# Wide attention: row sums of the exponentials over one block instead of two, with four more additions on VectorE

## The chip, the cores and the metric

The kernel runs on one core of a Trainium2 chip. The metric is the device time of one execution in microseconds. Five compute resources appear in the profile: TensorE (PE for its matmuls, PEld for its weight loads), VectorE (DVE), ScalarE (ACT), GpSimd (POOL) and SyncE (SP), which here only issues DMAs.

## What is computed

Eight layers of a small transformer run in one launch, in float32, on x of 8 batches x 512 rows x 128 columns. The change touches layer 3 alone, the wide attention with 32 heads of 32 columns:

```python
qkv = x @ w_qkv                       # x is layer-normed, w_qkv is 128 x 3072
q, k, v = heads(qkv)                  # 32 heads, DIM_HEAD = 32
dots = einsum('bhnd,bhmd->bhnm', q, k) * 32 ** -0.5
attn = softmax(dots, axis=-1)
out = einsum('bhnm,bhmd->bhnd', attn, v)
out = out.reshape(b, n, 1024) @ w_out + b_out
out = (out - mu) / sqrt(var + 1e-6) * ln_gamma + ln_beta
```

The other layers are a small attention (twice, 16 heads), a mixture of experts (twice), a linear attention and a SwiGLU (twice). They are not changed.

## The kernel before

`attend_wide` splits the work into 64 groups, NG = B * U: for each of 8 batches, U = 8 groups of HG = 4 heads. A loop over steps (`run`) works on five groups at a time, as a software pipeline written out by hand. In a step numbered (i, c), with c from 1 to 8 inside batch i, group n(k) = 8 i + c - k is in its stage k:

- Stage 0: q and k are projected on TensorE (`project_q`, `project_k`), split into a high part by ScalarE (`high`) and a low part by VectorE (`low`), and laid out as stacks q4 and k4 of 96 rows by DMAs on SP's queue (`load_q`, `load_k`, three DMAs of 256 KB each). `load_q` waits for q_lo_done, `load_k` for k_lo_done.
- Stage 1: `scores`, 16 matmuls of 128 x 512 (one for each head j and block of queries b), and a row maximum of each on VectorE (line 1303). They use three PSUM banks, so the scores three slots later wait for a maximum.
- Stage 2: the maxima are split (`high_tops` on ScalarE, `low_tops` on GpSimd), transposed (`turn_tops` on VectorE) and written as rows 96 and 97 of q4 by four small DMAs.
- Stage 3: `shifted_scores`, 16 matmuls whose rows 96 and 97 subtract the maxima (k4's two rows hold -1, written once by memsets at line 871); ScalarE takes the exponential of each (line 1182) into e; v is projected (`project_v`).
- Stage 4: `product` multiplies e with v. GpSimd adds the four blocks of keys in pairs (line 920: e[:, j, 0:2] + e[:, j, 2:4] into e_pair, one instruction per head of 128 x 1024). `sums` multiplies the two blocks of e_pair with ones, four heads side by side in the array. `turn_l` on VectorE takes the result.
- Stage 5: reciprocal, transpose back (`turn_r`), normalisation on GpSimd (`o_norm`, line 928), `project_out`.

Each engine's program goes through 16 slots (j, b), j and b from 0 to 3, and the order of its work is the order of the `if` lines in its `step`. TensorE's step begins with a wait for the stack loads of its scores. In slot (j, b) it does one scores matmul, one shifted one and then what the `if` lines add: q's projection in (0,0), half the product in (0,1), k's projection in (0,3), the other half in (1,1), v in (1,3), the output projection in (2,3), the row sums in (3,0). SP's order in a step is: q's three DMAs, the four row DMAs of the maxima, k's three DMAs. Some steps of a batch carry more on VectorE: c = 5 the bias, c = 6 the row statistics of y, c = 7 its scaling (followed by three additions on GpSimd, `sum_x`), c = 8 the statistics of x and the norm of the batch after the next one's input (`normalise`, line 206), which TensorE transposes at the end of that step.

Before the loop VectorE normalises the first batch, TensorE transposes it and projects the first three groups at once. GpSimd sets the constant rows of k4 at the start, and TensorE waits for those (set_up) before anything else. When the last q and k have been loaded, the remaining steps have no stage 0.

Of the kernel before, what the change touches and what calls it, by code (L numbers as in the profile page):

```python
# [20 lines left out]
ALU = mybir.AluOpType  # L21
# [8 lines left out]
TB = S // P  # L30
TILES = B * TB
HG = 4
# [741 lines left out]
def attend_wide(nc, g, name, scale, wide):  # L774
# [7 lines left out]
    NG = B * U  # L782
    RQ = 4
    W = U * P
    with Phase(nc, name) as ph:
# [12 lines left out]
        e_pair = ph.sb("e_pair", [P, HG, 2, S])  # L798
# [13 lines left out]
        set_up = ph.sem("set_up")  # L812
# [9 lines left out]
        sums_done, l_turned, recip_done, r_done, o_done, y_ready, y_added = (  # L822
            ph.sem(k) for k in ("sums_done", "l_turned", "recip_done", "r_done", "o_done", "y_ready", "y_added"))


# [18 lines left out]
        def goes_on(st):  # L844

            return st.has(0) and st.n(0) > FIRST
# [19 lines left out]
        with nc.Block() as block:  # L866
            @block.gpsimd
            def _(pool):

                for r in range(RQ):  # L870
                    pool.memset(k4[r][KROWS:KROWS + 2].bitcast(F32), -1.0).then_inc(set_up, 1)
# [107 lines left out]
            def _(pe):  # L979
                pe.wait_ge(set_up, RQ + 1)  # L980
                pe.wait_ge(wide.loaded, 16 * wide.LOADS)
# [80 lines left out]
                def sums(st):  # L1062
                    n = st.n(4)
                    if n < NG:
                        pe.wait_ge(pair_done, HG * n)

                    pe.wait_ge(o_copied, n)
                    blocks = 2 if n < NG else TB
                    for kb in range(blocks):
                        for j in range(HG):  # L1070
                            src = e_pair[:, j, kb, :] if n < NG else e[st.slot(4, 2)][:, j, kb, :]
                            ins = pe.matmul(g.ps[32 * j:32 * j + 32, PV_BANK, :], ones[:], src,  # L1072
                                            start=(kb == 0), stop=(kb == blocks - 1))
                    ins.then_inc(sums_done, 1)
# [14 lines left out]
                def step(st):  # L1089
                    if st.has(1):  # L1090
                        pe.wait_ge(loaded[st.slot(1, RQ)], 16 * 6 * st.use(1, RQ))
                    if st.has(3):
                        pe.wait_ge(row_loaded[st.slot(3, RQ)], 16 * 4 * st.use(3, RQ))
                    for j in range(HG):
                        for b in range(TB):
# [6 lines left out]
                            if (j, b) == (0, 1) and st.has(4):  # L1102
                                product(st.n(4), st.slot(4, 2), (0, 1))
                            if (j, b) == (0, 3) and goes_on(st):
                                project_k(st)
# [18 lines left out]
            def _(act):  # L1124
# [47 lines left out]
                def step(st):  # L1172
                    for j in range(HG):
                        for b in range(TB):
# [11 lines left out]
                            if (j, b) == (0, 1) and st.has(2):  # L1186
                                high_tops(st)
                            if (j, b) == (1, 0) and goes_on(st):
                                high(st, PROJ_BANK, k_ready, k_hi, 1.0, k_hi_done)
# [18 lines left out]
            def _(dve):  # L1208
# [7 lines left out]
                def recip(st):  # L1216
                    n = st.n(5)
                    dve.wait_ge(l_turned, n)
                    dve.reciprocal(r_tok[:], r_sb[:].rearrange("p (c b) -> p c b", b=32)[:, :, 0]
                                   ).then_inc(recip_done, 1)  # L1220

                def turn_r(st):
# [70 lines left out]
                def step(st):  # L1293
                    for j in range(HG):
                        for qb in range(TB):
# [15 lines left out]
                            if (j, qb) == (1, 0) and st.has(5):  # L1311
                                turn_r(st)
                            if (j, qb) == (1, 1) and goes_on(st):
                                low(st, PROJ_BANK, k_hi_done, k_hi, k_lo, 1.0, k_lo_done)
                            if (j, qb) == (2, 1) and next_batch(st):

                                dve.wait_ge(xp_ready, st.i + 1)
                                normalise(dve, g.x_all, g.mean_var, g.rstd, st.i + 2, xn, xn_done)
                            if (j, qb) == (3, 1) and st.c == 5 and st.has(5):
                                add_bias(st)  # L1320
# [1506 lines left out]
```

## Time and profile before

| | |
|---|---|
| Median of three runs | 3944.79 us (3940.9 to 3946.11) |
| Profiled execution, first to last instruction | 3937.9 us, mean granted TensorE clock 0.940 |
| Wide attention within it | 1184.4 to about 2445 us |
| TensorE matmuls, busy over the whole span | 3409.9 us (87%) |
| VectorE | 3005.3 us (76%) |
| ScalarE | 2470.1 us (63%) |
| GpSimd | 1247.9 us (32%) |

The profile is of one execution. Its times are in microseconds, durations of single instructions in nanoseconds where marked. An idle time in brackets stands before the instruction, with what released it. TensorE's matmul ends are modelled and its instructions are pipelined, so a busy TensorE is not one at its peak, and the start of a weight load (PEld) is often the sharper mark of when TensorE could go on.

### The profile page before, as it was taken

The numbers are of one execution on the slowest core, as the hardware profiler recorded it, in microseconds if no ns is written. First come the engines' busy times: TensorE is split into PE (matmuls) and PEld (weight loads), VectorE is DVE, ScalarE is ACT, GpSimd is POOL, SyncE is SP. The second block draws the span as 40 slices with busy tenths as digits, with TensorE's granted clock in tenths as the row PEclk, the third lists the DMA queues.
The fourth block names the chain that finished last, engine by engine and source line by source line (L and its number), as shares of the span: only waits on it lengthen the run. The fifth ranks groups of instructions, "written<-read, shape, count | busy, mean of one in ns | idle before, by whom it ended". The sixth has DMA issues, their size and how long they took to land. (4 is left out here: it accounts for less than half of the span.)

```text
span 3937.9 us, 57523 instructions
## 1 busy us (share of the span) xinstructions
PE 3409.9 (87%) x18424; PEld 2101.7 (53%) x18424; DVE 3005.3 (76%) x6990; ACT 2470.1 (63%) x4540; POOL 1247.9 (32%) x990
## 2 busy tenths in 40 slices
PE   6888888787976999999999997879799999968875
PEld 3555555565753555555555554657466666643433
DVE  7999999756875776777777774668778888759994
ACT  4888888645742555556556554457379999852325
POOL 1000000144532665665665664445400000030111
PEclk9999999988996999999999998889899999988877
DMA  4222212113336666666666661134332222210000
GB/s 138 54 46 53 52 34 31 32 45 102 138 133 81 87 88 86 84 87 89 82 88 89 85 86 21 50 111 138 116 107 48 37 40 48 31 36 0 1 1 22
DMA packets 206308, 265.33 MB, mean 67 GB/s; under 512 B 95749, under 2 KB 107334, under 8 KB 205883
## 3 DMA queue, kind: packets, MB, share of 16 engines
q1 hardware_dynamic: 196282, 240.66, 34.6%
q0 software_dynamic: 9728, 20.99, 1.6%
q8 instruction: 152, 2.49, 0.3%
q14 instruction: 146, 1.19, 0.1%
HBM read 102.77 MB, written 57.08 MB: 41 GB/s over the span
## 5 line engine op out<-in xcount | busy, mean ns | idle before, releaser
L1303 DVE TENSOR_REDUCE at_b_top<-ps 128x1 f32<-128x512 f32 x1024 | 661.8, 681 | 344.2 <-PE ps L1034 343.5
L1182 ACT ACTIVATE at_b_e<-ps 128x512 f32<-128x512 f32 x1024 | 581.9, 599 | 476.8 <-PE ps L1046 464.4
L649 ACT ACTIVATE at_a_e<-at_a_logits,at_a_neg_top 128x512 f32<-128x512 f32 x1024 | 656.2, 716 | 120.7 <-DVE at_a_neg_top L709 119.0
L920 POOL TENSOR_TENSOR at_b_e_pair<-at_b_e 128x1024 f32<-128x1024 f32 x252 | 594.3, 2378 | 398.3 <-PE ps L1072 395.6
L569 PE MATMUL ps<-at_a_in_k,at_a_in_q 96*128 96x512 f32 x1024 | 476.2, 490 | 144.4 <-DVE at_a_clipped L677 118.6
L1034 PE MATMUL ps<-at_b_k,at_b_q 96*128 96x512 f32 x1024 | 499.5, 493 | 32.6 <-DMA at_b_k<-at_b_k_hi 25.6
L1046 PE MATMUL ps<-at_b_q,at_b_k 98*128 98x512 f32 x1024 | 424.5, 418 | 16.0 <-ACT at_b_e L1182 14.8
L705 DVE CUSTOM_DVE_ANT_0 at_a_logits<-ps,at_a_in_strip 128x512 f32<-128x512 f32 x512 | 340.7, 689 | 84.0 <-PE ps L569 33.2
L569 PEld LDWEIGHTS ps<-at_a_in_k,at_a_in_q 96*128 96x128 f32 x1024 | 184.5, 190 | 356.9 <-DVE at_a_clipped L677 209.4
L514 POOL COPY at_a_v<-at_a_in_v_all 128x128 f32<-128x128 f32 x64 | 34.8, 549 | 1062.5 <-PE ps L592 1062.5
L677 DVE TENSOR_SCALAR at_a_clipped<-ps 128x512 f32<-128x512 f32 x512 | 352.7, 689 | 20.2 <-PE ps L569 19.1
L699 DVE CUSTOM_DVE_ANT_0 at_a_logits<-at_a_clipped,at_a_in_decay_strip 128x512 f32<-128x512 f32 x512 | 347.4, 683 | 0.0
L1034 PEld LDWEIGHTS ps<-at_b_k,at_b_q 96*128 96x128 f32 x1024 | 197.4, 193 | 265.1 <-issue 107.3
L2326 POOL DMA_INDIRECT y_slots<-moe_y_tok,moe_idx x176 | 217.7, 1237 | 245.9 <-DVE moe_y_tok L2598 205.1
L582 PE MATMUL ps<-ident,at_a_e 128*128 128x128 f32 x2048 | 288.3, 274 | 2.3 <-ACT at_a_in_eT_even L642 2.3
L582 PE MATMUL ps<-flip,at_a_e 128*128 128x128 f32 x2048 | 287.6, 273 | 0.2
L2482 ACT ACTIVATE moe_gate<-ps 128x512 f32<-128x512 f32 x240 | 143.5, 598 | 222.1 <-PE ps L2378 222.1
L1046 PEld LDWEIGHTS ps<-at_b_q,at_b_k 98*128 98x128 f32 x1024 | 194.5, 191 | 143.2 <-ACT at_b_e L1182 122.8
L582 PEld LDWEIGHTS ps<-ident,at_a_e 128*128 128x128 f32 x2048 | 248.7, 141 | 34.8 <-ACT at_a_e L649 2.5
L582 PEld LDWEIGHTS ps<-flip,at_a_e 128*128 128x128 f32 x2048 | 248.5, 141 | 32.6 <-issue 1.1
L1057 PE MATMUL ps<-at_b_e,at_b_v 128*32 128x512 f32 x2048 | 248.5, 604 | 1.7 <-ACT at_b_e L1182 1.7
L2612 DVE TENSOR_TENSOR moe_h<-moe_gate,ps 128x512 f32<-128x512 f32 x240 | 164.8, 687 | 109.9 <-ACT moe_gate L2482 106.5
(338 smaller groups left out, 6513.1 us busy)
## 6 DMA issues: line engine op xcount, KB each, us to landing
moe_stage<-in_moe_w SPq DMA_DIRECT2D x46, 768.0 KB, 4.2
at_b_q<-at_b_q_hi SPq DMA_DIRECT2D x124, 256.0 KB, 5.7
at_b_k<-at_b_k_hi SPq DMA_DIRECT2D x124, 256.0 KB, 7.3
at_b_q<-at_b_q_lo SPq DMA_DIRECT2D x62, 256.0 KB, 7.6
at_b_k<-at_b_k_lo SPq DMA_DIRECT2D x62, 256.0 KB, 8.0
slot_rows<-empty_slots SPq DMA_DIRECT2D x44, 288.0 KB, 5.4
moe_xg<-slot_rows SPq DMA_DIRECT2D x44, 288.0 KB, 4.5
at_a_in_q<-q_hi SPq DMA_DIRECT2D x128, 64.0 KB
```

The costliest lines, as they stand in the source:

```text
L569: pe.matmul(g.ps[:, S_BANK + qb % 2, :], q4[r][0:KROWS, j, qb * P:(qb + 1) * P], k4[r][0:KROWS, j, :], start=True, stop=True).then_inc(s_r ...
L582: ins = pe.transpose(bank, block, g.ident[:] if decay else g.flip[:])
L649: act.activation(e[:, j, qb, :], logits[:, j % 2, qb, :], ACT.Exp, bias=neg_top[:, j % 2, qb:qb + 1]).then_inc(exp_done, 1)
L677: dve.tensor_scalar(clipped[:, qb, :], g.ps[:, S_BANK + qb % 2, :], -CLAMP, CLAMP, ALU.max, ALU.min).then_inc(clip_done, 1)
L699: dve.tensor_tensor_reduce(logits[:, j % 2, qb, :], clipped[:, qb, :], decay_strip[:, cols], 1.0, -3e38, ALU.mult, ALU.max, top[:, j % 2, ...
L705: dve.tensor_tensor_reduce(logits[:, j % 2, qb, :], g.ps[:, S_BANK + qb % 2, :], strip[:, j, cols], 1.0, -3e38, ALU.add, ALU.max, top[:, j ...
L920: pool.tensor_tensor(e_pair[:, j, :, :], e[r][:, j, 0:2, :], e[r][:, j, 2:4, :], ALU.add).then_inc(pair_done, 1)
L1034: pe.matmul(g.ps[:, bank, :], q4[r][0:KROWS, j, qb * P:(qb + 1) * P], k4[r][0:KROWS, j, :], start=True, stop=True).then_inc(s_ready, 1)
L1046: pe.matmul(g.ps[:, shifted_bank(n, kb), :], k4[r][0:KROWS + 2, j, kb * P:(kb + 1) * P], q4[r][0:KROWS + 2, j, :], start=True, stop=True). ...
L1057: ins = pe.matmul(g.ps[32 * j:32 * j + 32, PV_BANK, :], v4[r][:, kb, 32 * j:32 * j + 32], e[r][:, j, kb, :], start=(kb == 0), stop=(kb == ...
L1182: act.activation(e[r][:, j, b, :], g.ps[:, shifted_bank(n, b), :], ACT.Exp).then_inc(exp_done, 1)
L1303: dve.tensor_reduce(top[:, t, j, qb:qb + 1], g.ps[:, bank, :], AX_X, ALU.max).then_inc(max_done, 1)
```

## The change

Six edits in `attend_wide`:

1. VectorE adds the two blocks of e_pair of each head into block 0 (`add_quad`), after a wait for GpSimd's pair of that head. The four additions stand in slots (0,1), (1,1), (1,3) and (2,0).
2. `sums` waits for the four additions (quad_done) and multiplies one block instead of two, in all groups but the last.
3. TensorE projects k in slot (0,2) instead of (0,3); ScalarE takes its high part in (0,3) instead of (1,0), VectorE its low part in (1,0) instead of (1,1).
4. GpSimd waits for the norm of the first batch (xn_done) before it sets the constant rows of k4.
5. TensorE's wait for set_up moves from its start to the step in which the first shifted scores are computed.
6. One semaphore more, quad_done.

```diff
+        quad_done = ph.sem("quad_done")
...
+                pool.wait_ge(xn_done, TB)
                 for r in range(RQ):
                     pool.memset(k4[r][KROWS:KROWS + 2].bitcast(F32), -1.0).then_inc(set_up, 1)
...
             def _(pe):
-                pe.wait_ge(set_up, RQ + 1)
                 pe.wait_ge(wide.loaded, 16 * wide.LOADS)
...
                 def sums(st):
                     n = st.n(4)
                     if n < NG:
-                        pe.wait_ge(pair_done, HG * n)
+                        pe.wait_ge(quad_done, HG * n)
 
                     pe.wait_ge(o_copied, n)
-                    blocks = 2 if n < NG else TB
+                    blocks = 1 if n < NG else TB
...
                     if st.has(3):
                         pe.wait_ge(row_loaded[st.slot(3, RQ)], 16 * 4 * st.use(3, RQ))
+                        if st.n(3) == 1:
+                            pe.wait_ge(set_up, RQ + 1)
...
-                            if (j, b) == (0, 3) and goes_on(st):
+                            if (j, b) == (0, 2) and goes_on(st):
                                 project_k(st)
...
-                            if (j, b) == (1, 0) and goes_on(st):
+                            if (j, b) == (0, 3) and goes_on(st):
                                 high(st, PROJ_BANK, k_ready, k_hi, 1.0, k_hi_done)
...
+                def add_quad(st, j):
+
+                    dve.wait_ge(pair_done, HG * (st.n(4) - 1) + j + 1)
+                    dve.tensor_tensor(e_pair[:, j, 0, :], e_pair[:, j, 0, :], e_pair[:, j, 1, :], ALU.add
+                                      ).then_inc(quad_done, 1)
...
-                            if (j, qb) == (1, 1) and goes_on(st):
+                            if (j, qb) == (1, 0) and goes_on(st):
                                 low(st, PROJ_BANK, k_hi_done, k_hi, k_lo, 1.0, k_lo_done)
...
+                            if (j, qb) == (0, 1) and st.has(4) and st.n(4) < NG:
+                                add_quad(st, 0)
+                            if (j, qb) == (1, 1) and st.has(4) and st.n(4) < NG:
+                                add_quad(st, 1)
+                            if (j, qb) == (1, 3) and st.has(4) and st.n(4) < NG:
+                                add_quad(st, 2)
+                            if (j, qb) == (2, 0) and st.has(4) and st.n(4) < NG:
+                                add_quad(st, 3)
```

In the slots (0,1) and (1,0) the new lines stand behind the reciprocal and `turn_r`.

## Rows read from the trace of the kernel before

**Rows 1.** Windows, 200 us: busy us by engine, clock, DMA share.

```profile
1500.00:1700.00 200.00, 195.64 (x1076) 101.53 (x1075) 144.63 (x266) 120.33 (x232) 125.01 (x73) 1.00 0.67 87
```

**Rows 2.** Timeline of one step: start us, duration us, engine, instruction, [idle before].

```profile
1668.18 0.19 PEld L1034 LDWEIGHTS ps<-at_b_k,at_b_q 96*128 96x128 f32 x1 [0.48 <-DMA at_b_k<-at_b_k_hi]
...
1670.65 0.68 DVE L1271 SCALAR_TENSOR_TENSOR at_b_q_lo<-ps,at_b_q_hi 128x512 fp32r<-128x512 f32 x1
...
1671.25 0.24 DVE L1219 RECIPROCAL at_b_r_tok<-at_b_r_sb 128x16 f32<-128x16 f32 x1
1671.26 4.72 POOL L920 TENSOR_TENSOR at_b_e_pair<-at_b_e 128x1024 f32<-128x1024 f32 x2
...
1672.57 1.29 DVE L1303 TENSOR_REDUCE at_b_top<-ps 128x1 f32<-128x512 f32 x2 [1.07 <-PE ps L1034]
...
1673.08 1.02 PE L1013 MATMUL ps<-at_b_xT,at_b_in_w 128*128 128x512 f32 x2
...
1673.78 0.20 DVE L1287 STREAM_TRANSPOSE at_b_topsT<-at_b_tops 128x32 f32<-128x32 f32 x1
...
1682.84 1.92 PE L1072 MATMUL ps<-at_b_e_pair,at_b_ones 128*32 128x512 f32 x16
...
1684.69 0.19 PEld L1034 LDWEIGHTS ps<-at_b_k,at_b_q 96*128 96x128 f32 x1 [0.84 <-issue]
...
1686.83 0.19 PEld L1034 LDWEIGHTS ps<-at_b_k,at_b_q 96*128 96x128 f32 x1 [0.53 <-DMA at_b_k<-at_b_k_hi]
```

**Rows 3.** Waits over 43 steps: engine, releaser: total us, times, longest.

```profile
PEld ps L1034 <- DMA at_b_k<-at_b_k_hi: 19.2, 38, 1.1
```

**Rows 4.** Timeline of DMA issues: that step, then a late one, its successor.

```profile
1671.36 1.19 SPq L951 DMA_DIRECT2D at_b_q<-at_b_q_hi  x2
...
1676.89 0.59 SPq L957 DMA_DIRECT2D at_b_k<-at_b_k_hi  x1
...
2210.20 1.20 SPq L951 DMA_DIRECT2D at_b_q<-at_b_q_hi  x2
...
2216.30 0.59 SPq L957 DMA_DIRECT2D at_b_k<-at_b_k_hi  x1
...
2225.70 0.19 PEld L1034 LDWEIGHTS ps<-at_b_k,at_b_q 96*128 96x128 f32 x1 [0.50 <-DMA at_b_k<-at_b_k_hi]
```

**Rows 5.** Window after another late issue of k (1621.98).

```profile
1622.00:1623.00 1.00, 1.00 (x9) 0.91 (x8) 1.00 (x6) 0.90 (x2) 0.07 (x1) 1.00 0.72 80
```

**Rows 6.** Source lines, minimum/median/maximum ns: a VectorE addition, GpSimd's pairs.

```profile
L1846 DVE TENSOR_TENSOR x_all<-x_all,lin_yg x8: 683/687/693, 3643.7 to 3858.3; 128x512 f32<-128x512 f32 x8
...
L920 POOL TENSOR_TENSOR at_b_e_pair<-at_b_e x252: 2354/2377/2422, 1244.0 to 2412.7; 128x1024 f32<-128x1024 f32 x126
```

**Rows 7.** Sources: GpSimd's copy (first, second small attention), first norm, memsets.

```profile
L514 POOL COPY at_a_v<-at_a_in_v_all x32: 288/844/846, 65.1 to 678.9; 128x128 f32<-128x128 f32 x32
...
L514 POOL COPY at_a_v<-at_a_in_v_all x32: 287/293/294, 2893.2 to 3375.6; 128x128 f32<-128x128 f32 x32
...
L206 DVE TENSOR_SCALAR at_b_xn<-x_all,mean_var,rstd x4: 1612/1764/1904, 1184.4 to 1186.5; 128x128 f32<-128x128 f32 x4
...
L871 POOL MEMSET at_b_k<- x4: 1799/1874/1951, 1184.4 to 1189.9; 2x2048 f32 x4
```

**Rows 8.** Groups by line, 1400 to 2200 us: count, busy us, mean ns.

```profile
L894 POOL TENSOR_TENSOR at_b_y_tok<-at_b_y_tok,at_b_in_gb 128x512 f32<-128x512 f32 x6 | 7.7, 1282 | 11.4 <-DVE at_b_y_tok L1257 11.4
L1257 DVE TENSOR_SCALAR at_b_y_tok<-at_b_y_tok,at_b_y_mv,at_b_y_rstd 128x128 f32<-128x128 f32 x24 | 6.6, 340 | 0.0
...
L206 DVE TENSOR_SCALAR at_b_xn<-x_all,mean_var,rstd 128x128 f32<-128x128 f32 x20 | 5.5, 342 | 0.0
...
L1241 DVE BATCH_NORM_STATS2 at_b_row_stats<-at_b_y_tok 128x6 f32<-128x128 f32 x24 | 5.2, 278 | 0.0
```

**Rows 9.** Timeline at the start of the stage.

```profile
1184.44 3.77 DVE L206 TENSOR_SCALAR at_b_xn<-x_all,mean_var,rstd 128x128 f32<-128x128 f32 x4
1191.74 0.72 PEld L987 LDWEIGHTS ps<-ident,at_b_xn 128*128 128x128 f32 x4 [15.05 <-POOL at_b_k L871]
```

## The prediction

> **What bounds the kernel now.** I read four views in this order: the busy shares of the stage that the diff touches, the timeline of one step in it, who released the engine that looks full, and the DMA issues behind that release. The stage is wide attention, from 1184 to 2445 us. In its middle TensorE is busy 195.64 of 200 us, VectorE 144.63, GpSimd 125.01 [rows 1], which reads like a TensorE bound. The timeline of one of its 64 steps says otherwise. The step starts with the scores weight load at 1668.18, which sat idle 0.48 us for the DMA of k, and the next starts at 1686.83 with 0.53 us of the same idleness [rows 2]. The waits over 800 us, which are 43 steps, show that load waiting for the DMA of k 38 times [rows 3]. So nearly every step begins when its k has landed, not when TensorE is free; a busy sum that includes matmuls in flight hides this.
>
> Where does that landing time come from? Step start 1668.18, q_lo done 1671.33, q's three DMAs issued from 1671.36 (start + 3.18), k's from 1676.89 (q + 5.53), next start 1686.83 (q + 15.47) [rows 2, 4]. The period of 18.6 us is 3.18 + 15.4: a loop through the DMA queue. Is it k's issue or the amount of data that sets 15.4? A step in which k is issued late answers: q at 2210.20, k at 2216.30 (q + 6.10), and the next start, again released by the DMA of k, at 2225.70, which is q + 15.50 [rows 4]. An issue 0.57 us later did not move the landing. In the window just after such a late issue the DMA share dips to 0.72 [rows 5], so the q data has by then about run out: 6.1 is near the edge, and a still later k has no more cover. TensorE's own slack at the step's end is only some 0.3 us, the idle part beyond the usual hand-over.
>
> **Part 1, the row sums of one block.** Four column-tiled matmuls fewer per step. The eight now take 1.85 us from 1682.84 to the next load at 1684.69 [rows 2]; half is 0.9 us. TensorE saves it in each of some 60 steps, 54 us in all if TensorE set the period. But 38 of 43 steps wait for k, so in the steady part the saving goes into a longer wait for k, which rises from 0.5 to some 1.4 us. Steps that do not wait gain at most the 0.3 us by which landings differ: 2 us in all, and I count none. After the last loads have landed the loop has three more steps with halved sums; there TensorE or GpSimd sets the pace, so I take 2 us of their 2.7.
>
> **Part 2, VectorE's four additions per step.** Their form, 128x512 with both inputs in SBUF, costs 687 ns alone [rows 6], 0.6 back to back because neighbours overlap by 0.08. VectorE's 13.4 us per step (144.63/200 x 18.6) hold 0.6 of the batch's own work, so a plain step has 12.8, and 15.2 with the additions. That fits in 18.6. By place: the first addition falls after the reciprocal, into 1.07 us of idleness behind the first half of the value product [rows 2]; the others follow when GpSimd's pairs have long been there, so no one waits for quad_done. VectorE catches up by slot (3,0).
>
> The danger is what runs on GpSimd at that moment. Its pair additions read SBUF for 2377 ns each [rows 6]. The rows show that VectorE and GpSimd do hold each other up on SBUF. A GpSimd copy 128x128 takes 293 ns (median) in the second small attention, where VectorE's scores instruction has one SBUF input, and 844 ns in the first, where that instruction has two [rows 7]. In the other direction VectorE's norm of 128x128, 342 ns elsewhere, takes 1764 beside GpSimd's memsets of 1874 [rows 7]: it waits for about one whole GpSimd instruction and then gets in before the next one. That VectorE's addition waits likewise for a GpSimd addition is what no row shows; its bounds are 0 and one pair addition, 2.38 us. I take the wait as real, because both neighbouring rows show it. The Trainium skill ("SBUF — State Buffer", section "Who interferes with whom") states just this case: a VectorE instruction with two SBUF inputs contends with a GpSimd instruction that reads SBUF, whoever starts first keeps the pair of ports for the whole instruction. By that rule too the additions would be blocked; without it they would cost 0.6 us each.
>
> Now the places, as offsets from the step's start [rows 2]. GpSimd starts its third pair at +3.08 (after the low tops). VectorE ends the reciprocal at +3.31 and starts addition 0: it comes 0.2 us too late in every step, and waits till +5.46. It ends at +6.1 instead of +3.9, 1.7 after the reduction (0,2) was due at +4.39. Addition 1 (about +9.9) may touch the end of o_norm, 0.1 us. Additions 2 and 3 meet an idle GpSimd in plain steps. VectorE's sum is then 15.2 + 2.1 + 0.1 = 17.4, still under 18.6.
>
> **Part 3, k one slot up.** It does not bring k's DMA forward. SP issues in order: q, the four row DMAs of the tops, then k. k follows the transposed tops (done 1673.98) by 2.9 us, which is the issue of those four [rows 2, 4]. They wait for the transposed tops, and now k's matmul (busy 1.02 us, of which some 0.85 hold up the next one [rows 2]) stands ahead of the scores (0,3), whose maximum VectorE takes just before it turns the tops. So the tops move from q + 2.6 to q + 3.4 and k to some q + 6.1, exactly the late case of [rows 4], at no cost. k_lo is earlier but nobody takes it earlier. With addition 0 blocked, reductions (0,2) and (0,3) end at +7.3, tops +7.4 (q + 4.2), k at q + 6.9 to 7.1. That is 0.8 beyond the case which was free. Cost between 0 and 0.8 us per step; I take 0.4, because the slowest DMA engines end over a microsecond after the others and keep some backlog.
>
> **By kind of step.** Plain steps (c = 1 to 5, 37 that load): 37 x 0.4 = 15. With c = 6, bn_stats (0.87 us for four, [rows 8]) at (0,2) pushes k to q + 7.8: 1.0 (0.2 to 1.7) x 7 = 7. With c = 7, y_scale (1.1 us) precedes three GpSimd additions of 1.28 us [rows 8] back to back, into which additions 2 and 3 run: 12.8 + 2.4 + 1.1 + 2.1 + 1.4 = 19.8 us of VectorE, over 18.6, about 1.3 x 7 = 9. With c = 8 (stats, gather and the next norm, 0.87, some 0.4 for four aggregates shorter than these, and 1.1, and addition 2 behind GpSimd's root): 12.8 + 2.4 + 2.35 + 2.1 + 0.9 = 20.6, so 2.0 x 7 = 14. Sum +45 us.
>
> **Part 4, memsets behind the norm.** TensorE's first transpose waits for the memsets until 1191.74 [rows 9]; the norm, undisturbed, takes 4 x 0.28 = 1.1 us from 1184.44 and ends at 1185.55. The transposes start at 1185.7, and everything to the first scores follows from them: -6 us. The memsets (7.3 us) then lie under the projections. The VectorE instructions there have one PSUM and one SBUF input, as those that run beside the pairs undisturbed; their rows are first needed at the first shifted scores, 40 us later. Bounds -4 to -6.5.
>
> **Sum.** +45 - 6 - 2 = +37 us. The profiled execution took 3937.9 us, the median of the runs is 3944.8; I add the difference to the median: 3982.
>
> **Rivals.**
> No blocking: the two engines share without loss. For it: VectorE's reductions and transposes beside the pairs are undisturbed. Against it: the stretched copy [rows 7]. Then the steady part is unchanged (k at q + 6.1 is free), and head, tail and a few unbound steps give -6 - 2 - 2 = -10: 3935, faster. It decides at a wait of 0.
> Blocked but covered: the slow DMA engines absorb k at q + 6.9 wholly, and c = 7, 8 cost half: +15 - 8 = +7 or less, within a few us of now: 3945.
> TensorE sets the period after all: 60 x 0.9 = 54 off: 3885. The 38 waits for k speak against it.
> VectorE loses to both pairs: GpSimd's fourth pair follows at once and addition 0 ends at +8.4. Then k goes at q + 9.2, 2.5 us over the free case in each of 60 steps: about 4130. Against it: the norm got in between two memsets.
>
> **How the numbers follow.** Forecast 0.6; no blocking 0.2; covered 0.13; TensorE 0.02; both pairs 0.05. About 0.2% (8 us) is what a measurement of this kernel can tell from no change. No blocking at -10 is just over that, so I give faster 0.2, same 0.16 (covered, and part of the first), slower 0.64. The forecast's own range has plain steps at 0 to 0.8, c = 6 to 8 at half to one and a half: -3 to +67 us. To take in no blocking it starts at 3932; the upper end is 4012.
>
> **What would show it.** Right: addition 0 takes about 2.8 us in the trace and the others 0.7 except in c = 7 and 8; k's issue at q + 6.9; step period near 19.0, 20.6 in c = 8; the first transposes at 1185.7; TensorE's wait for k grows. Wrong: all additions at 0.69 us and k at q + 6.1 (no blocking); k at q + 6.9 and the next start still at q + 15.4 (covered); a period under 18.2 (TensorE).

## The result and the profile after

| | before | after |
|---|---|---|
| Median | 3943.3 us (3938.8 to 3946.1, 6 runs) | 3955.3 us (3948.7 to 3967.9, 6 runs) |
| Ratio | | 1.0037, interval 1.0023 to 1.0050 |
| Profiled span | 3937.9 us | 3952.4 us |
| VectorE busy, whole span | 3005.3 us | 3277.4 us |
| TensorE matmuls, busy | 3409.9 us | 3390.0 us |

It is slower, as forecast, but by 12 us at the median and not by 37. Here is the profile of the changed kernel, in the order of the rows shown of before.

Windows, the same 200 us as [rows 1] (span, then busy us of TensorE's matmuls, its loads, VectorE, ScalarE, GpSimd, granted clock, DMA share, GB/s):

```profile
1500.00:1700.00 200.00, 191.39 (x996) 98.79 (x993) 187.74 (x304) 118.86 (x228) 126.69 (x71) 1.00 0.65 88
```

VectorE went from 144.63 to 187.74 us, which is 4.0 us more per step for four additions that take 2.4 when nothing disturbs them. The timeline of one plain step, as [rows 2, 4], shows where the rest is:

```profile
1664.62 0.19 PEld L1035 LDWEIGHTS ps<-at_b_k,at_b_q 96*128 96x128 f32 x1 [0.69 <-DMA at_b_k<-at_b_k_hi]
...
1667.70 0.24 DVE L1222 RECIPROCAL at_b_r_tok<-at_b_r_sb 128x16 f32<-128x16 f32 x1
1667.70 5.14 POOL L922 TENSOR_TENSOR at_b_e_pair<-at_b_e 128x1024 f32<-128x1024 f32 x2
1667.81 1.20 SPq L953 DMA_DIRECT2D at_b_q<-at_b_q_hi  x2
1667.86 2.76 DVE L1228 TENSOR_TENSOR at_b_e_pair<-at_b_e_pair 128x512 f32<-128x512 f32 x1
...
1670.54 1.27 DVE L1312 TENSOR_REDUCE at_b_top<-ps 128x1 f32<-128x512 f32 x2
...
1671.74 0.19 DVE L1296 STREAM_TRANSPOSE at_b_topsT<-at_b_tops 128x32 f32<-128x32 f32 x1
...
1674.65 0.59 SPq L959 DMA_DIRECT2D at_b_k<-at_b_k_hi  x1
...
1679.82 1.06 PE L1073 MATMUL ps<-at_b_e_pair,at_b_ones 128*32 128x512 f32 x8
...
1682.90 0.19 PEld L1035 LDWEIGHTS ps<-at_b_k,at_b_q 96*128 96x128 f32 x1 [0.47 <-DMA at_b_k<-at_b_k_hi]
```

Addition 0 starts 0.16 us after GpSimd's third pair and takes 2.76 us; the maxima are transposed 7.12 us after the step's start for 5.60 before, and k's DMA goes at q + 6.84 instead of q + 5.53. But the next step starts at q + 15.09, not later than before (q + 15.47). The other end of the step also moved as expected: the row sums take 1.06 us for 1.92. The waits over the same 800 us as [rows 3] (engine, releaser: total us, times, longest), and the source lines as [rows 6, 7] (minimum/median/maximum ns):

```profile
PEld ps L1035 <- DVE at_b_top L1312: 119.6, 176, 3.1
...
PEld ps L1035 <- DMA at_b_k<-at_b_k_hi: 22.5, 35, 1.1
```

```profile
L1228 DVE TENSOR_TENSOR at_b_e_pair<-at_b_e_pair x252: 626/854/5156, 1258.3 to 2425.7; 128x512 f32<-128x512 f32 x126
...
L922 POOL TENSOR_TENSOR at_b_e_pair<-at_b_e x252: 2352/2375/2863, 1240.5 to 2422.4; 128x1024 f32<-128x1024 f32 x126
...
L873 POOL MEMSET at_b_k<- x4: 1799/1799/1802, 1187.4 to 1192.6; 2x2048 f32 x4
```

Steps still begin with k's landing in most cases, and TensorE now waits for maxima more often, inside the step (54.7 us in 113 waits of before had the releaser L1303). The maximum of 5156 ns is new and unforeseen in number: two additions in the loop waited through both GpSimd pairs. The start of the stage, as [rows 9]:

```profile
1186.18 1.11 DVE L206 TENSOR_SCALAR at_b_xn<-x_all,mean_var,rstd 128x128 f32<-128x128 f32 x4
1187.35 7.03 POOL L873 MEMSET at_b_k<- 2x2048 f32 x4 [31.80 <-DVE at_b_xn L206]
1187.41 0.72 PEld L988 LDWEIGHTS ps<-ident,at_b_xn 128*128 128x128 f32 x4 [8.98 <-issue]
```

The norm is undisturbed, and the transposes start 1.23 us after it, for 7.30 before.

**The ledger of the two profiled executions.** I take the time from one issue of q to the next, which is a step's period, and add them up by kind of step (60 periods from q's first issue in the loop at 1238.18 to the last at 2370.27; before 1242.64 to 2359.45):

| Part | before | after | difference | forecast |
|---|---|---|---|---|
| Stage start to the first q issue of the loop | 58.2 | 52.0 | -6.2 | -6 |
| c = 1 to 5, two disturbed steps apart | 689.8 | 684.2 | -5.6 | +15 |
| the excess of two disturbed steps | | 8.3 | +8.3 | 0 |
| c = 6 | 148.4 | 151.9 | +3.5 | +7 |
| c = 7 | 148.7 | 158.5 | +9.8 | +9 |
| c = 8 | 129.9 | 129.2 | -0.7 | +14 |
| last q issue to the end of the stage (VectorE's last statistics of x) | 84.9 | 84.8 | -0.1 | -2 |
| Stage | 1259.9 | 1268.9 | +9.0 | +37 |

The remaining 5.5 us between the two spans lie in layers that the change does not touch: 1.7 us ahead of the stage and 3.9 behind it. In the profiled executions of all kernels here the stage starts between 1180.6 and 1189.9 us, though the code ahead of it is the same in each. So a difference of a few us between two spans is not yet one of the stage.

Three stretches of the timeline explain the terms. First a step with c = 6, in which k goes late: q, k, and the next step's load.

```profile
1573.49 1.20 SPq L953 DMA_DIRECT2D at_b_q<-at_b_q_hi  x2
...
1581.11 0.59 SPq L959 DMA_DIRECT2D at_b_k<-at_b_k_hi  x1
...
1589.42 0.19 PEld L1035 LDWEIGHTS ps<-at_b_k,at_b_q 96*128 96x128 f32 x1 [0.51 <-DMA at_b_k<-at_b_k_hi]
```

Here k goes at q + 7.62 and has landed at q + 15.93. So an issue at q + 6.84 is covered by q's own traffic and one at q + 7.62 is not. Second, a step with c = 8:

```profile
1607.65 4.72 POOL L922 TENSOR_TENSOR at_b_e_pair<-at_b_e 128x1024 f32<-128x1024 f32 x2 [1.44 <-PE ps L1073]
...
1612.31 0.63 DVE L1228 TENSOR_TENSOR at_b_e_pair<-at_b_e_pair 128x512 f32<-128x512 f32 x1
...
1612.33 0.69 POOL L907 TENSOR_TENSOR at_b_tops<-at_b_top,at_b_tops 128x16 fp32r<-128x16 f32 x1
1612.98 4.73 POOL L922 TENSOR_TENSOR at_b_e_pair<-at_b_e 128x1024 f32<-128x1024 f32 x2
```

GpSimd runs late in this step. It is not held up by its own three additions of c = 7, which have ended at 1606.2; it stood idle for 1.44 us until TensorE's row sums of c = 7, a slow step, were done. Its first pair starts 1.3 us ahead of the step's first load, for 2.05 in the plain step above. So VectorE comes first and GpSimd's small instruction is the one that waits (0.69 us for 0.22). Third, one of the two disturbed steps, timeline and then windows:

```profile
1779.97 0.21 POOL L907 TENSOR_TENSOR at_b_tops<-at_b_top,at_b_tops 128x16 fp32r<-128x16 f32 x1
1780.15 4.68 POOL L922 TENSOR_TENSOR at_b_e_pair<-at_b_e 128x1024 f32<-128x1024 f32 x2
...
1780.24 5.14 DVE L1228 TENSOR_TENSOR at_b_e_pair<-at_b_e_pair 128x512 f32<-128x512 f32 x1
...
1786.04 0.51 PE L1035 MATMUL ps<-at_b_k,at_b_q 96*128 96x512 f32 x1 [2.67 <-DVE at_b_top L1312]
```

```profile
1783.00:1787.00 4.00, 1.33 (x8) 0.46 (x10) 4.00 (x5) 1.70 (x4) 1.83 (x1) 1.00 0.99 113
1787.00:1790.40 3.40, 3.40 (x17) 0.87 (x10) 2.84 (x5) 0.41 (x1) 1.27 (x1) 0.53 0.03 5
```

The addition waits until GpSimd has ended its fourth pair too; TensorE stands idle for 2.67 us, and after that its granted clock is 0.53, near the lower of its two levels (1.2 of 2.4 GHz). This step and the next disturbed one have periods of 22.15 and 23.19 us.

### The profile page after: what moved, and what is told of

The parts are those of the page before. It is cut to its first block and busy times, and to the rows that moved or that the text cites. A ratio compares the mean times of both kernels' runs of the same rounds, so it can differ in the third digit from the quotient of the medians.

```text
span 3952.4 us, 56768 instructions
## 1 busy us (share of the span) xinstructions
PE 3390.0 (86%) x17920; PEld 2090.3 (53%) x17920; DVE 3277.4 (83%) x7242; ACT 2472.9 (63%) x4540; POOL 1284.6 (33%) x990
## 5 line engine op out<-in xcount | busy, mean ns | idle before, releaser
L922 POOL TENSOR_TENSOR at_b_e_pair<-at_b_e 128x1024 f32<-128x1024 f32 x252 | 615.8, 2464 | 333.6 <-PE ps L1073 330.8
L1035 PE MATMUL ps<-at_b_k,at_b_q 96*128 96x512 f32 x1024 | 515.2, 509 | 79.0 <-DVE at_b_top L1312 38.0
L677 DVE TENSOR_SCALAR at_a_clipped<-ps 128x512 f32<-128x512 f32 x512 | 352.3, 688 | 19.3 <-PE ps L569 18.2
L1228 DVE TENSOR_TENSOR at_b_e_pair<-at_b_e_pair 128x512 f32<-128x512 f32 x252 | 319.4, 1268 | 1.5 <-POOL at_b_e_pair L922 1.5
```

The source lines that it names most:

```text
L677: dve.tensor_scalar(clipped[:, qb, :], g.ps[:, S_BANK + qb % 2, :], -CLAMP, CLAMP, ALU.max, ALU.min).then_inc(clip_done, 1)
L922: pool.tensor_tensor(e_pair[:, j, :, :], e[r][:, j, 0:2, :], e[r][:, j, 2:4, :], ALU.add).then_inc(pair_done, 1)
L1035: pe.matmul(g.ps[:, bank, :], q4[r][0:KROWS, j, qb * P:(qb + 1) * P], k4[r][0:KROWS, j, :], start=True, stop=True).then_inc(s_ready, 1)
L1228: dve.tensor_tensor(e_pair[:, j, 0, :], e_pair[:, j, 0, :], e_pair[:, j, 1, :], ALU.add).then_inc(quad_done, 1)
```

## The experiments

All kernels were timed beside the kernel before; differences in microseconds are between the two medians of one comparison. "Period" is that of q's issues in the loop, 18.61 on average before and 18.87 after.

**1. The head alone.** The kernel before with the memsets behind the norm.

```diff
+                pool.wait_ge(xn_done, TB)
...
-                pe.wait_ge(set_up, RQ + 1)
+                        if st.n(3) == 1:
+                            pe.wait_ge(set_up, RQ + 1)
```

> The kernel before with only the memsets behind the first norm and TensorE's wait for them moved to the first shifted scores. My theory: the first transposes follow the norm at once, 6 us less from the start of the stage to the first q load of the loop (58.2 before), nothing else changes: -6 us in all. Rival (the start is bound by the DMAs that follow, not by the memsets): under 2 us of change.

Measured 3935.9 us, ratio 0.9986 (0.9977 to 0.9996), -5. The period stays at 18.60. Part 4 is right in place and size, and it is a gain inside a change that as a whole loses.

**2. Half of the row sums, no additions.** An edit of the kernel before. It leaves out half of each row sum, so its output is not that of the attention.

```diff
-                    blocks = 2 if n < NG else TB
+                    blocks = 1 if n < NG else TB
```

> The kernel before with the row sums taken over one block of e_pair and no additions on VectorE; it leaves half of each row sum out. My theory: the step's period is set by the DMA loop of q and k, so TensorE's 0.9 us per step turns into a longer wait for k and the period stays at 18.6 (at most 3 us less in all, plus 2 in the last steps). Rival (TensorE sets the period): 17.7 us per step, some 54 us less.

Measured 3950.8 us, ratio 1.0023 (1.0013 to 1.0033): 10 us slower, for less work; expected was about no change. Waits from 1400 to 2200 us, and windows of a plain stretch and of a later one:

```profile
PEld ps L1034 <- DMA at_b_k<-at_b_k_hi: 53.9, 43, 1.7
```

```profile
1483.00:1507.00 24.00, 23.01 (x124) 12.41 (x123) 17.72 (x33) 15.15 (x30) 12.47 (x7) 1.00 0.72 90
...
1508.40:1511.90 3.50, 3.50 (x10) 1.66 (x13) 1.13 (x2) 1.24 (x3) 1.67 (x1) 0.54 0.02 5
```

The saved time went where I said, into the wait for k: 53.9 us in 43 waits for 19.2 in 38. TensorE did not set the period. What I had not seen is that the clock can fall. Five times between 1350 and 2300 us the granted clock fell to about half, as in the second window, which begins just after TensorE waited for k; a step with such a stretch takes 19.7 to 20.1 us for 18.6, together some 7 us. Before, there is no such stretch there. The other steps give 3 us back, so the whole loop is 3.8 us longer than before.

That does not explain the 10 us. Here are the first norm and VectorE's last statistics, start and end of the stage, in this kernel, then the end in the kernel before, whose start is in [rows 9]:

```profile
1189.85 3.77 DVE L206 TENSOR_SCALAR at_b_xn<-x_all,mean_var,rstd 128x128 f32<-128x128 f32 x4
...
2451.97 0.38 DVE L1246 BATCH_NORM_AGGREGATE mean_var<-at_b_row_stats 128x2 f32<-128x6 f32 x4
```

```profile
2444.00 0.38 DVE L1246 BATCH_NORM_AGGREGATE mean_var<-at_b_row_stats 128x2 f32<-128x6 f32 x4
```

The stage takes 1262.5 us for 1259.9, only 2.6 more. The other 9 us between the two spans lie ahead of it and behind it, in code that is the same, and stay unexplained. What the trace shows is that the saving bought nothing in the stage.

**3. The same additions with one input.** Each addition is replaced by a transpose of block 1 into block 0, of the same size and in the same place, in the kernel after. It leaves out the sum of the two blocks.

```diff
-                    dve.tensor_tensor(e_pair[:, j, 0, :], e_pair[:, j, 0, :], e_pair[:, j, 1, :], ALU.add
-                                      ).then_inc(quad_done, 1)
+                    dve.transpose(e_pair[:, j, 0, :], e_pair[:, j, 1, :]).then_inc(quad_done, 1)
```

> The changed kernel with the four additions replaced by a block transpose of e_pair's second block into its first, of the same 128x512 elements and about the same 0.70 us on VectorE but with one SBUF input; the sums are then not the row sums. Theory (two SBUF inputs are what collides with GpSimd's pairs): the first of the four takes 0.7 instead of 2.76 us, those of c = 7 too, no step has a 5.1 us one, k goes out at q + 6.1, c = 7 comes back from 19.7 to about 18.6 us, the whole is 20 to 25 us faster than the changed kernel, that is 8 to 10 us under the one before. Rival (VectorE's load alone makes it slow): as slow as the changed kernel, +12 to +15.

Measured 3931.6 us, ratio 0.9979 (0.9970 to 0.9989), -9.5. The source line of the replacement:

```profile
L1228 DVE STREAM_TRANSPOSE at_b_e_pair<-at_b_e_pair x252: 650/691/712, 1253.0 to 2400.5; 128x512 f32<-128x512 f32 x126
```

None of 252 instructions waits, c = 7 takes 18.5 us for 19.7, and no step is disturbed. Same engine, same length, same slots, same semaphores: the 22 to 24 us between this kernel and the changed one hang on what the instruction reads or does, and not on VectorE's load. A row of the changed kernel tells which of the two. The bias of c = 5 is added by the same operation on the same 128x512, but with one of its inputs in PSUM, and it falls under a GpSimd pair:

```profile
1568.29 4.71 POOL L922 TENSOR_TENSOR at_b_e_pair<-at_b_e 128x1024 f32<-128x1024 f32 x2 [6.52 <-PE ps L1073]
...
1569.19 0.68 DVE L1241 TENSOR_TENSOR at_b_y_tok<-ps,at_b_in_bias 128x512 f32<-128x512 f32 x1
```

Seven of its eight instructions overlap with a pair, and all take 680 to 692 ns. So it is the second input from SBUF.

**4. q's high rows issued early.** `load_q` waits for q_hi_done before its first two DMAs and for q_lo_done only before the third, in the kernel before.

```diff
-                    sp.wait_ge(q_lo_done, n)
+                    sp.wait_ge(q_hi_done, n)
                     for row, src in ((0, hi), (32, hi), (64, lo)):
+                        if row == 64:
+                            sp.wait_ge(q_lo_done, n)
```

> The kernel before, where SP issues the two DMAs of q's high part as soon as that is done and waits for the low part only ahead of the third. Theory (a loop from step start over q's issue to the landing of k sets the period): q goes out 0.7 us earlier in the step, the period falls until TensorE binds, by its slack of about 0.3 us: 18.3 us, -15 to -20 us in all. Rival (TensorE or the amount of data alone sets the period): no change within 3 us.

Measured 3920.7 us, ratio 0.9949 (0.9932 to 0.9965), -20. Plain steps take 18.18 us for 18.6, and no step from 1400 to 2200 us waits for k. The loop through the DMA queue did set the period of before. TensorE's own is 18.18.

**5. Additions late.** In the kernel after they are moved to (1,2), (1,3), (2,0), (2,2), after GpSimd's pairs have ended. The diff shows the first; the other three are moved likewise.

```diff
-                            if (j, qb) == (0, 1) and st.has(4) and st.n(4) < NG:
+                            if (j, qb) == (1, 2) and st.has(4) and st.n(4) < NG:
                                 add_quad(st, 0)
```

> The changed kernel with the four additions in slots (1,2), (1,3), (2,0), (2,2). Theory: no addition waits for a pair, k at q + 6.1, plain steps and c = 6 at 18.45 to 18.6, no clock drops; c = 7 still loses 1.2 us to the three GpSimd additions of sum_x; in all 0 to +4 us against the kernel before, some 10 less than the changed one. Rival (the cost is VectorE's load, wherever it stands): +12 as the changed kernel.

Measured 3951.0 us, ratio 1.0021 (1.0011 to 1.0030), +9: a miss. No addition in the loop waits for more than 1.4 us, and plain steps are those of before, 18.6. But c = 7 takes 19.9 to 20.6 us (+11.6 in all over before) and c = 8 19.2 (+4.5). With the head's -6 and 0.7 less in c = 6 that is the +9. Two things stand behind the loss. Four of the seven c = 7 steps of 19.9 to 20.6 us hold a stretch of 3.4 us at half clock and take 20.5 to 20.6, the others 19.9. And VectorE's overload in c = 7 and c = 8 had been thought of as a sum; it seems to be a matter of place too, for the additions now stand behind y's scaling, late in the step. That second part was not tested by itself.

**6. The two together: late additions and q early.**

> The changed kernel with the four additions in slots (1,2), (1,3), (2,0), (2,2), where GpSimd's pairs are over, and q's two high DMAs issued ahead of the low part. Theory: the additions take 0.7 us except in c = 7; the loop through the DMA queue is 2.5 + 15.3 = 17.8 us, TensorE needs 18.2 - 0.9 = 17.3, so plain steps come to 17.8 and c = 7 to 19.5; 35 to 45 us under the kernel before. Rival (VectorE, now near full, or a falling clock of TensorE binds first): 18.2 or more per step, no better than q early alone (-20).

Measured 3916.3 us, ratio 0.9932 (0.9915 to 0.9948), -25, less than expected. Plain steps take 17.65 us, for 18.18 without the halved sums, so the change's idea does pay once the loop is loosened: 0.53 us a step. c = 7 (20.0) and c = 8 (19.2) take 14 + 5 us of it back, against 18.18 and 18.49 of the kernel without additions.

**7. Addition 0 ahead of the reciprocal**, in the kernel after.

```diff
+                            if (j, qb) == (0, 1) and st.has(4) and st.n(4) < NG:
+                                add_quad(st, 0)
                             if (j, qb) == (0, 1) and st.has(5):
                                 recip(st)
```

> The changed kernel with the first addition ahead of the reciprocal, 0.24 us earlier, at step start + 3.07, as GpSimd's third pair starts at + 3.08. Theory (whoever starts first keeps the other out): the addition gets in first, takes under 1 us instead of 2.76, the pair after it is later by 0.6, k goes at q + 6.1, no step has a 5.1 us addition; plain steps stay at 18.45 to 18.6, c = 6 returns to 18.6; some 10 us under the changed kernel. Rival (GpSimd has precedence whenever both want the port): 2.9 us as before and the same total as the changed kernel.

Measured 3947.0 us, ratio 1.0013 (1.0004 to 1.0023), 7 to 8 us better than the changed kernel. Additions over 2 us in the loop, ahead of its last three steps, fall from 50 to 1, c = 6 is back at 18.5, k goes at q + 6.06. Plain steps are at 18.62 and not faster than with k at q + 6.84 (18.45). That is the clearest sign that the blocked addition cost the plain steps nothing.

**8. k's projection in its old slot**, its high and low parts too, in the kernel after.

```diff
-                            if (j, b) == (0, 2) and goes_on(st):
+                            if (j, b) == (0, 3) and goes_on(st):
                                 project_k(st)
```

> The changed kernel with k's projection back in its old slots. Theory: with the first addition blocked the tops come at q + 4.15 whatever k's place, so k still goes at q + 6.85 and lands at q + 15.3: within 2 us of the changed kernel. Rival (k's new place costs or gives something of its own): over 4 us of difference.

Measured 3955.9 us, ratio 1.0037 (1.0022 to 1.0052), the same as the changed kernel; k goes at q + 6.86, tops at q + 4.16. The place of k's projection is worth nothing either way.

**9. The changed kernel with q early.** The edit of experiment 4, on the kernel after.

> The changed kernel with its additions where it has them, but q's two high rows issued as soon as q_hi is there, some 0.9 us earlier than q_lo. Theory (the loop through the DMA queue binds the plain steps, and VectorE binds c = 7): q goes at start + 2.25, the late k at q + 7.8 has been seen to land at about q + 15.9 (c = 6 of the changed kernel), so a plain step takes 17.7 to 18.2; c = 7 stays at 19.7, c = 8 at about 18.2. 45 x 18.0 + 7 x 19.7 + 7 x 18.2 is a mean of 18.2 for 18.6 before: -23, with the head -29 against before, 3912. Rival (the blocked addition costs what I forecast once nothing covers it): plain steps at 18.6 and more, no better than before plus the head, 3936 or more.

Measured 3948.3 us (3945.1 to 3968.3), ratio 1.0021 (1.0011 to 1.0031), +8.5 for a forecast of -29. The source line, and windows from the middle of one of the disturbed steps on (the profiled execution, of 3966.5 us, is among the slowest):

```profile
L1230 DVE TENSOR_TENSOR at_b_e_pair<-at_b_e_pair x252: 625/681/5181, 1254.8 to 2438.5; 128x512 f32<-128x512 f32 x126
```

```profile
1510.00:1514.70 4.70, 2.91 (x14) 1.44 (x8) 4.70 (x1) 2.17 (x4) 4.37 (x2) 1.00 1.09 153
1514.80:1521.50 6.70, 5.92 (x21) 2.11 (x22) 4.94 (x10) 0.60 (x1) 1.27 (x1) 0.50 0.30 53
```

Nine additions in the loop took 4.85 to 5.18 us, and their steps 21.9 to 23.5 us for some 18.4. The rival "both pairs" came true here more often than in the change itself. Why it is more often with q early was not tested.

**10. The same without additions in c = 7 and c = 8.** Two groups in eight keep two blocks; the edit of kernel 9 for the first addition and the sums:

```diff
+        def light(n):
+            return n % U not in (3, 4)
...
-                    blocks = 1 if n < NG else TB
+                    blocks = (1 if light(n) else 2) if n < NG else TB
...
-                            if (j, qb) == (0, 1) and st.has(4) and st.n(4) < NG:
+                            if (j, qb) == (0, 1) and st.has(4) and st.n(4) < NG and light(st.n(4)):
```

> As the kernel above, but the groups whose third additions would fall in steps c = 7 and c = 8 have none and keep two blocks of row sums; the computation is complete. Theory (the change loses by c = 7, where VectorE has more than a step's work, and by nothing else): c = 7 falls from 19.7 to 18.2, c = 8 stays, plain steps as above: 7 x 1.5 = 10 us less than the kernel above, about -39 against before, 3902. Rival (the cost in c = 7 comes from the norm's scaling and GpSimd's additions, not from the third additions): no difference from the kernel above.

Measured 3929.6 us, ratio 0.9975 (0.9965 to 0.9986), -10 for a forecast of -39: a miss. c = 7 falls to 18.4 as expected. Plain steps take 18.3, and not 17.7 to 18.2 as kernel 9 was to have, and their timeline shows the loop at work again:

```profile
1491.75 1.19 SPq L961 DMA_DIRECT2D at_b_q<-at_b_q_hi  x2
...
1499.52 0.59 SPq L967 DMA_DIRECT2D at_b_k<-at_b_k_hi  x1
...
1507.81 0.19 PEld L1043 LDWEIGHTS ps<-at_b_k,at_b_q 96*128 96x128 f32 x1 [0.53 <-DMA at_b_k<-at_b_k_hi]
```

k goes at q + 7.77 and has landed at q + 16.06. In c = 6 of this kernel it goes at q + 8.54 and lands at q + 16.83. With q + 7.62 and + 15.93 above, that is 8.3 us from issue to landing each time, while issues from q + 5.5 to q + 6.9 land at q + 14.8 to 15.7 in nearly every step of all traces, with no trend to later. The two lines cross near q + 7.0. So here a blocked addition does cost its time, since q moved and k did not.

**11. Head and q early, no additions.**

> The kernel before with the memsets behind the first norm and q's high rows early; no additions on VectorE, two blocks of row sums, k's projection in its old slot. Theory: the two gains are in different places and add: -20 - 5 = -25, 3916. It is the mark that any version with third additions has to beat. Rival: the earlier start changes nothing that the loop has not got already, -20.

Measured 3913.3 us, ratio 0.9930 (0.9914 to 0.9947), -26.5. The two gains add. Kernels 9 and 10 are behind it and kernel 6 level with it (-25): up to here the additions on VectorE bring nothing.

**12. The same with half of the row sums and no additions.**

> The kernel above with the row sums of one block and no third additions: half of each row sum is left out, so this is the price of TensorE's work alone, without its cost on VectorE. Theory (TensorE sets the period once q goes early, as its period of 18.18 for 17.64 with halved sums says): 0.54 x 60 = 32 off the kernel above, -57 against before, 3884. Rival (idle TensorE loses its clock, as in the half sums alone, where five stretches at half clock appeared in the loop): no such gain, -25 to -35, with stretches of granted clock 0.5 inside the loop.

Measured 3874.6 us, ratio 0.9836 (0.9820 to 0.9853), -65 for a forecast of -57. The windows:

```profile
1500.00:1700.00 200.00, 195.74 (x1048) 103.19 (x1050) 150.72 (x280) 124.93 (x241) 131.17 (x77) 1.00 0.67 91
```

It leaves out half of each row sum, as kernel 2. The stage took 2.6 us more with that saving in experiment 2; here it gives -39 against kernel 11, in the stage as at the median, or 0.6 us a step (17.65 for 18.25). Nearly all of it can be had at once because q is early: k lands at q + 15.3 as ever and most steps wait for it again (37 waits from 1400 to 2200 us), but for 14.3 us in all and not for 53.9. No stretch of the loop from 1300 to 2350 us is at half clock. What one edit is worth depends on what sets the period.

**13. Neither collision nor overload.** Late additions as in 5, none in c = 7 and c = 8 as in 10, q early.

> The changed kernel with q's high rows early, the third additions in slots (1,2), (1,3), (2,0), (2,2), and none of them in steps c = 7 and c = 8, whose groups keep two blocks; the computation is complete. Theory (the cost is addition 0 behind the pairs, and the overfull VectorE in c = 7 and c = 8; with neither, the halved sums pay): plain steps 17.65 as in the kernel with late additions and q early, c = 7 at 18.45 and c = 8 at 18.7 as in the mixed kernel. Mean 46 x 17.7 + 7 x 18.45 + 7 x 18.7 over 60 = 17.9 for 18.61 before: -43, with the head -48, 3893. Rival (the third additions cost by VectorE's fullness alone, wherever they stand): no better than the kernel without any, 3913.

Measured 3901.2 us (3900.4 to 3901.7), ratio 0.9896 (0.9880 to 0.9913), -41 for a forecast of -48. It is the best complete kernel of all, 54 us below the changed one. Source line and windows:

```profile
L1239 DVE TENSOR_TENSOR at_b_e_pair<-at_b_e_pair x188: 676/683/2869, 1261.4 to 2370.7; 128x512 f32<-128x512 f32 x188
```

```profile
1500.00:1700.00 200.00, 198.71 (x1054) 103.59 (x1054) 168.31 (x309) 122.51 (x237) 125.71 (x74) 1.00 0.65 90
```

The additions now take 683 ns, plain steps 17.65, c = 7 18.43, and TensorE is busy 198.71 of 200 us. The 12 us that its stage gains on that of kernel 11 (1217.3 for 1229.7) are what the row sums of one block are worth in six of eight groups when their additions disturb no one.

**14. The same with addition 0 early, ahead of the reciprocal.**

> As the kernel above, but the additions in slots (0,1), (1,1), (1,3), (2,0) as in the changed kernel, addition 0 ahead of the reciprocal instead of behind it. Theory (what matters is that addition 0 starts before GpSimd's third pair): addition 0 takes 0.63 to 0.7 us, k goes at q + 7.0 instead of q + 7.8 and lands at q + 15.4, plain steps 17.65 to 17.8: 3893 to 3900. Rival (an addition near the pairs is at their mercy: with q early GpSimd comes sooner and wins again in a part of the steps): additions of 2.8 or 5.2 us appear, plain steps 18.3, 3925 as the mixed kernel.

Measured 3919.2 us, ratio 0.9936 (0.9919 to 0.9953), 18 us worse than kernel 13. Plain steps are even 0.06 us shorter, 17.58. The rival came true, but in c = 6 alone, with periods of 19.5 to 23.4 us in the seven steps with row statistics:

```profile
1563.22 0.68 DVE L1291 SCALAR_TENSOR_TENSOR at_b_q_lo<-ps,at_b_q_hi 128x512 fp32r<-128x512 f32 x1
1563.82 5.00 DVE L1239 TENSOR_TENSOR at_b_e_pair<-at_b_e_pair 128x512 f32<-128x512 f32 x1
...
1563.59 4.69 POOL L928 TENSOR_TENSOR at_b_e_pair<-at_b_e 128x1024 f32<-128x1024 f32 x2
```

Here addition 0 starts 0.23 us behind GpSimd and waits through both pairs again, as in three of the seven; in the other four it comes 0.22 to 0.23 us behind too and waits for one (2.68 us). Why the order is turned in c = 6 was not traced further.

## Why the prediction was wrong in size and right in kind

**What bounds the kernel**: right. Experiment 4 moved q and the period followed, and experiment 2 took work from TensorE and the waits for k took it up.

**Part 2, the blocked addition**: right. 2.76 us for a forecast of 2.8, tops at q + 4.15 for q + 4.2, k at q + 6.85 for q + 6.9 to 7.1; experiment 3 and the bias row beside it show that the second input is the cause. The Trainium skill ("SBUF — State Buffer", section "Who interferes with whom") says that VectorE with two SBUF inputs and a GpSimd instruction that reads SBUF exclude each other, and that the later one fully blocks; these traces agree, in both directions: 2.76 us for 0.69 on VectorE, 0.69 for 0.22 on GpSimd.

**The step that failed: "By kind of step", what a late k costs in plain steps.** I put k's issue at "0.8 beyond the case which was free" and took 0.4 of 0.8 us for 37 steps, +15, because the slowest DMA engines would keep some backlog. The ledger has -5.6. The cover ends near q + 7.0 (experiment 10, and c = 6), and k at q + 6.85 stayed just inside. The end "0" of my bounds was the true one, and the rival "blocked but covered", 0.13, described the plain steps. I had read the edge from one window with a DMA share of 0.72 [rows 5], which says that traffic thins out, and not when k would be the last to arrive. The page of the profile before had a better sign (count, KB each, median us from issue to landing):

```profile
at_b_q<-at_b_q_lo SPq DMA_DIRECT2D x62, 256.0 KB, 7.6
```

This is q's third DMA. Issued at q + 1.24, it lands at q + 8.8, so q's data were still arriving 2.7 us after the "late" k of q + 6.1. For c = 6 I took 1.0 us with k at q + 7.8; it went at q + 7.62 and cost 0.5. Why plain steps came out even 0.15 us shorter than before (landing at q + 15.3 for 15.4) was not tested.

**c = 8: +14 forecast, -0.7 measured.** My 20.6 us of VectorE work held 2.1 us for the blocked addition. In this step GpSimd is the late one and the addition takes 0.63 us. Without the 2.1 the same sum is 18.5, no longer over 18.6, and the step's end is set by k's landing again: k goes at q + 6.1 and the next step starts at q + 14.9 to 15.5 (periods of 18.1 to 18.7). I had used the order of the two engines in a plain step for all kinds of step.

**c = 7**: right in the mechanism, and the number partly by luck. Five of the seven steps take 19.67 us, 1.1 over 18.6, for 1.3 forecast; that would be 7.5 for all. The last two hold a stretch at half clock, take 20.8 to 20.9 and bring the sum to 9.8. Experiment 10 takes the additions out of c = 7 and has its time back (18.4).

**Both pairs**: the rival with 0.05, put down as all steps or none, came in 2 steps of 60, for 8.3 us, which the sum did not hold. My reason against it, that the first norm got in between two memsets, was one case of four instructions and no rule.

**Part 1**: right that the saving goes into the wait for k; it did not have that the clock can fall in the loop. In the profile of the changed kernel that happens four times, in the two disturbed steps and in two steps with c = 7, where it costs 1.2 us each (20.9 for 19.7). That longer waits bring the clock down is what kernels 2 and 12 suggest (53.9 us of waits for k with five stretches, 14.3 with none), not what they prove.

**Tail**: -2 forecast, -0.1 measured. There GpSimd's pairs and VectorE's additions meet again, and GpSimd loses as well; before, these two rows read 9.38 and 1.27.

```profile
2414.91 10.29 POOL L922 TENSOR_TENSOR at_b_e_pair<-at_b_e 128x1024 f32<-128x1024 f32 x4 [2.61 <-PE ps L1073]
2425.17 1.71 POOL L930 TENSOR_TENSOR at_b_o_norm<-at_b_o_sb,at_b_r_sb 128x512 f32<-128x512 f32 x1
```

**Part 3**: right that it brings nothing. **Part 4**: right, -6.2 in the profile and -5 at the median.

**The range and the rivals.** The lower end, "-3", does not follow from its terms: plain steps at 0 and c = 6 to 8 at half give 15 - 8 = +7. The rival "blocked but covered" has this +7 and comes nearest to the 12 measured, but not by its own terms: it halves c = 7 and c = 8, while c = 7 came in full and c = 8 at nothing, and the two disturbed steps made up 8 us.

## What to carry to other kernels

Find what closes the period before pricing an edit: here the same halved row sums gave nothing behind a DMA loop (the stage took 2.6 us more) and -39 us once two DMAs were issued 0.9 us earlier. Before placing a VectorE instruction with two SBUF inputs, look up, for each kind of step and not for the plain one alone, which of VectorE and GpSimd arrives first; a place that is clear of GpSimd by a microsecond beats an earlier one that wins by a tenth. Where a late transfer seems covered, look for an issue in the trace that is late enough to have moved the landing, and take the cost from the line through it.

## What the runs showed of the hardware that was not expected

- A VectorE addition that meets two GpSimd additions back to back waits for one of them (2.76 us, some 42 times in the changed kernel at 0.15 to 0.16 us behind GpSimd's start) or for both (4.85 to 5.18 us, 9 times in kernel 9, six of them 0.06 to 0.10 us behind, three at 0.38 to 0.39). The distance alone does not tell which, as at 0.22 to 0.24 us both are seen in kernel 14; what does was left open. The times of these kernels also spread more, 19 and 23 us in kernels after and 9, for 4 us and less in kernels 4, 11 and 13. But kernel 3, where nothing is blocked, spreads by 13 us in ten runs, so that the blocked additions make the spread is not shown.
- Less work on TensorE can leave it no faster: with half of the row sums gone the granted clock fell to about half (0.54 in one window) in five stretches of the loop, each in a step 1.1 to 1.5 us longer than the others, and the loop took 3.8 us more.
- From k's first issue to the landing of its last data takes 8.3 us when q's data have gone, and with an issue from q + 5.5 to about q + 7.0 it lands at q + 14.8 to 15.7 whenever it is made.
